# Sending the row sums from ScalarE's queue in two windows, and a second copy of the last rows for the scatter

## What was changed

In windows 0 and 1 the transfer of the sums is issued by ScalarE's instruction stream, right after the small work of the same step, and not by SyncE's; in windows 0 to 2 VectorE also waits for the previous store of the inverses before it overwrites them. For the last sequence (window 16, `w == NB`) ScalarE copies the normalised rows into a second tile, which lies in the memory of `v_sb`, once the attention is done with that; VectorE writes its last two columns, and the second eight scatters read the second tile, without waiting for the first eight and without the copy of the weights into `xn2`.

```diff
@@ -169,6 +169,8 @@
         turned = sb("turned", [P, CC, N])
         base = sb("base", [P, NT, C])
         h2 = sb("h2", [P, NT, C])
+
+        xn2_second = v_sb[:, :, :, :, :].rearrange("p g n h d -> p (g n h d)")[:, 0:NT * ROW].rearrange("p (n c) -> p n c", c=ROW)
 
         b_v_wide = h2[:, 0, :].rearrange("p (c n) -> p c n", c=CC)
         stat2 = sb("stat2", [P, NT, 6])
@@ -262,6 +264,8 @@
         slots_s = sem("slots_s")
         sent = sem("sent")
         second_s = sem("second_s")
+        copied_s = sem("copied_s")
+        second_at_s = sem("second_at_s")
         zeroed = sem("zeroed")
         ROUTE1, ROUTE2 = 26, 8
         LOADS = 8
@@ -348,7 +352,8 @@
                                 wait(sp, wide_in, 16 * i)
                                 wait(sp, on_s, w * G + lu // 2 * 2 - 1 + nh)
                                 wait(sp, heads_in, 16 * HG * i)
-                                sp.dma_start(sums[:, :], oT[HD:P:32, nh, :]).then_inc(sums_in, 16)
+                                if not 0 <= w < 2:
+                                    sp.dma_start(sums[:, :], oT[HD:P:32, nh, :]).then_inc(sums_in, 16)
                                 for h in range(HG):
                                     at = 64 * (lu % 2) + HD * h
                                     sp.dma_start(heads[at:at + HD, nh, :], oT[32 * h:32 * h + HD, nh, :]).then_inc(heads_in, 16)
@@ -495,13 +500,16 @@
                             if k == 0 and n == 0:
                                 wait(pool, slots_s, w * 3)
                                 pool.wait_ge(zeroed, 16 * (BLOCKS + 1))
+                            elif n == 0 and w == NB:
+                                pool.wait_ge(copied_s, 1)
+                                pool.wait_ge(second_at_s, 2)
                             elif n == 0:
                                 wait(pool, sent, (w * 2 - 1) * (16 * NT))
                                 pool.tensor_copy(xn2[:, :, C + 1], weight2[:, :, 1]).then_inc(second_s, 1)
                                 wait(pool, second_s, w)
                             for n in range(n, n + 1 if t < WIN - 1 else NT):
                                 pool.indirect_dma_start(dram["slots"], bass.IndirectOffsetOnAxis(ap=slot_at[:, n, k:k + 1], axis=0),
-                                                        xn2[:, n, :], None, bounds_check=SLOTS - 1, oob_is_err=False).then_inc(sent, 16)
+                                                        (xn2_second if w == NB and k == 1 else xn2)[:, n, :], None, bounds_check=SLOTS - 1, oob_is_err=False).then_inc(sent, 16)
 
                 pool.wait_ge(consts, CONSTS)
                 windows(window)
@@ -573,6 +581,18 @@
                                 wait(act, sums_in, 16 * ((u - 1) * 2 + nh + 1))
                                 act.activation(oT[:, nh, :], o_ps[:, :], ACT.Copy).then_inc(oT_s, 1)
                         empty_small(t, w, flags)
+                        if w == NB and t == RANK_AT - 2:
+                            act.wait_ge(av_s, NB * G * NT * 2)
+                            act.wait_ge(xn2_s, NB * NT)
+                            act.activation(xn2_second[:, :, 0:C], xn2[:, :, 0:C], ACT.Copy).then_inc(copied_s, 1)
+                        if 0 <= w < 2:
+                            for lu, nh in halves_of_heads(t, HEADS_AFTER):
+                                if here(flags, lu):
+
+                                    i = (w * G + lu) * 2 + nh
+                                    act.wait_ge(oT_s, i + 1)
+                                    wait(act, inverse_s, i)
+                                    act.dma_start(sums[:, :], oT[HD:P:32, nh, :]).then_inc(sums_in, 16)
                         if w < 0 and t == QK_AT[g] + 8 and here(flags, g + 2):
 
                             u = w * G + g + 2
@@ -675,8 +695,14 @@
                         dve.tensor_scalar(slot_at[:, :, :], slot[:, :, :], float(SLOTS), None, ALU.add).then_inc(slots_s, 1)
                         dve.tensor_copy(xn2[:, :, C], token[:, :]).then_inc(slots_s, 1)
                         dve.tensor_copy(xn2[:, :, C + 1], weight2[:, :, 0]).then_inc(slots_s, 1)
+                        if b == NB - 1:
+                            dve.wait_ge(av_s, NB * G * NT * 2)
+                            dve.tensor_copy(xn2_second[:, :, C], token[:, :]).then_inc(second_at_s, 1)
+                            dve.tensor_copy(xn2_second[:, :, C + 1], weight2[:, :, 1]).then_inc(second_at_s, 1)
                     elif at == 4:
                         dve.wait_ge(slots_s, b * 3 + 3)
+                        if b == NB - 1:
+                            dve.wait_ge(second_at_s, 2)
                         dve.tensor_scalar(token[:, :], token[:, :], float(N), None, ALU.add).then_inc(route2, 1)
                         dve.wait_ge(route2, k + 8)
 
@@ -716,6 +742,8 @@
                         for lu_heads, nh in halves_of_heads(t, INVERT_AFTER):
                             if here(flags, lu_heads):
                                 dve.wait_ge(sums_in, 16 * ((w * G + lu_heads) * 2 + nh + 1))
+                                if 0 <= w < 3:
+                                    wait(dve, inverse_out, 16 * ((w * G + lu_heads) * 2 + nh))
                                 dve.reciprocal(inverse[:, :], sums[:, :]).then_inc(inverse_s, 1)
                         if prv and (t - 3 in OUT_AT or t == OUT_AT[-1] + 4):
                             n = OUT_AT.index(t - 3) if t - 3 in OUT_AT else NT
```

## The computation

```python
h = table[tokens] + bias                                   # 16 x 1024 x 256
a = layernorm(h)
q, k, v = split(a @ w_qkv.T + b_qkv)                       # 16 heads of 16
attn = softmax(q @ k.T * HEAD_DIM ** -0.5)                 # 1024 x 1024 per head
h = h + (attn @ v) @ w_out.T + b_out
x = layernorm(h)
probs = sigmoid(x @ gate_w.T)                              # 16 experts, top 2
slot = expert * capacity + rank_in_expert                  # beyond capacity: dropped
padded = zeros(E * capacity, 256).at[slot].set(x_rep)      # capacity 2560
out_padded = gelu(padded @ w1[e]) @ w2[e]
h = h + sum over k of out_padded[slot_k] * weight_k
```

## The kernel as it stood

| | value |
|---|---|
| median of 3 runs | 4371.88 us (4366.06 to 4371.88) |
| the profiled execution: its own time | 4365.6 us |
| the profiled execution: span | 4363.9 us |
| mean granted TensorE clock | 0.976 of full |
| TensorE busy (PE) | 4185.3 us, 96% |
| VectorE busy (DVE) | 3392.4 us, 78% |
| ScalarE busy (ACT) | 2956.5 us, 68% |
| GpSimd busy (POOL) | 1703.8 us, 39% |

### One profiled run, no edit

How to read it: one execution, slowest core, us unless ns; L and a number is a source line. 1 busy time by engine, 2 the same in 40 slices (tenths; PEclk the granted TensorE clock), 3 DMA queues, 4 the chain that set the end, 5 groups by cost and what they waited for, 6 DMA issues and landing times. The chain is left out here.

```text
span 4363.9 us, 76621 instructions
## 1 busy us (share of the span) xinstructions
PE 4185.3 (96%) x28276; PEld 2150.0 (49%) x28276; DVE 3392.4 (78%) x6498; ACT 2956.5 (68%) x5554; POOL 1703.8 (39%) x1412
## 2 busy tenths in 40 slices
PE   6999999999999999999999999999994999999998
PEld 3333333333333333433333333333332999999997
DVE  6778889898989889898989898898972554555543
ACT  0777877878787878778787878778782444444443
POOL 2213334333334343333334343343222455555555
PEclk6989999999999999999999999999997999999999
DMA  3777335332343233333333333343311556555564
GB/s 67 167 169 180 76 55 85 52 71 42 63 54 62 43 61 57 59 53 52 62 53 63 44 61 48 59 62 51 52 29 49 93 107 109 105 109 98 107 110 64
DMA packets 268038, 327.61 MB, mean 75 GB/s; under 512 B 64529, under 2 KB 216849, under 8 KB 267665
## 3 DMA queue, kind: packets, MB, share of 16 engines
q1 hardware_dynamic: 202576, 256.98, 31.2%
q0 software_dynamic: 64512, 64.16, 10.3%
q10 hardware_dynamic: 576, 1.57, 0.3%
HBM read 94.01 MB, written 136.38 MB: 53 GB/s over the span
## 5 line engine op out<-in xcount | busy, mean ns | idle before, releaser
L709 DVE TENSOR_REDUCE half_max<-s_ps 128x1 f32<-128x512 f32 x4096 | 2596.0, 683 | 340.1 <-PE s_ps L859 327.0
L592 ACT ACTIVATE probs<-s_ps 128x512 f32<-128x512 f32 x4096 | 2221.0, 598 | 614.4 <-PE s_ps L866 586.2
L859 PE MATMUL s_ps<-k_stack,q_stack 48*128 48x512 f32 x4096 | 1561.0, 460 | 53.9 <-DVE half_max L709 32.6
L866 PE MATMUL s_ps<-q_stack,k_stack 50*128 50x512 f32 x4096 | 1546.6, 454 | 10.0 <-DMA k_stack<-qk_part 9.7
L866 PEld LDWEIGHTS s_ps<-q_stack,k_stack 50*128 50x128 f32 x4096 | 642.3, 186 | 1155.1 <-ACT probs L592 912.1
L892 PE MATMUL o_ps<-probs,v_sb 128*32 128x512 f32 (+1 forms) x10624 | 1165.0, 511 | 9.1 <-ACT oT L574 6.5
L999 POOL DMA_INDIRECT out_rows<-y,token_of x320 | 524.1, 1638 | 470.3 <-DMA out_rows<-y,token_of 203.2
L859 PEld LDWEIGHTS s_ps<-k_stack,q_stack 48*128 48x128 f32 x4096 | 632.1, 188 | 131.6 <-DVE half_max L709 110.4
L441 POOL TENSOR_TENSOR qk_part<-qk_full,qk_part 128x512 fp32r<-128x512 f32 x128 | 163.7, 1279 | 1057.2 <-ACT qk_part L531 1057.2
L1044 ACT ACTIVATE hid_full<-hid_ps 128x512 f32<-128x512 f32 x320 | 191.4, 598 | 543.3 <-PE hid_ps L1119 543.3
L1131 PE MATMUL y_ps<-w,hid 128*128 128x256 f32 x3840 | 479.6, 285 | 0.0
(11 more groups left out here) (127 smaller groups left out, 2761.1 us busy)
## 6 DMA issues: line engine op xcount, KB each, us to landing
q_stack<-qk_part SPq DMA_DIRECT2D x384, 128.0 KB, 6.9
k_stack<-qk_part SPq DMA_DIRECT2D x372, 128.0 KB, 7.3
slot_rows<-empty SPq DMA_DIRECT2D x80, 516.0 KB, 6.8
rows<-slot_rows SPq DMA_DIRECT2D x80, 516.0 KB, 4.5
heads<-oT SPq DMA_DIRECT2D x512, 32.0 KB
inverse_wide<-inverse_sums SPq DMA_DIRECT2D x128, 128.0 KB
out_rows<-h SPq DMA_DIRECT2D x16, 1024.0 KB, 4.4
w_raw<-in_w SPq DMA_DIRECT2D x32, 512.0 KB, 5.9
```

Source lines behind the costliest of these rows:

```text
L592: act.activation(probs[(t // 2) % 2][:, 2 * hp + i, :], s2_ps[:, ((w * WIN + t) * 2 + i) % RING, :], ACT.Exp, scale=HD ** -0.5).then_inc(e ...
L709: dve.tensor_reduce(half_max[u % 2][:, at, step % 2:step % 2 + 1], s1_ps[:, (u * SC + step * 2 + i) % RING, :], AX.X, ALU.max).then_inc(s1 ...
L859: pe.matmul(s1_ps[:, block % RING, :], q_stack[gb][at:at + KQ, pair * N + n * P:pair * N + n * P + P], k_stack[gb][at:at + KQ, cols:cols + ...
L866: pe.matmul(s2_ps[:, block % RING, :], k_stack[g][at:at + KS, hp * N + mt * P:hp * N + mt * P + P], q_stack[g][at:at + KS, cols:cols + 512 ...
```

## Timing with the edit

Faster: a run takes 0.81% less time than it did.

The changed kernel takes 4337.71 us (median of 4 runs, 4335.02 to 4340.99), the kernel before 4371.88 us; the ratio is 0.9919, with a 95% interval of 0.9905 to 0.9933. The profiled executions differ by 29.2 us in their spans (4363.9 and 4334.7).

The account below looks back on a forecast made before the run. TensorE, busy 99% in steady windows with VectorE close behind, was taken to bound the kernel. Terms 16 + 2 - 3 - 1 + 1.85 gave 16 us less: 4356 us from 4371.9, range 4345 to 4368.

Parts of the forecast that it names:

- The stops themselves: Windows 0 and 1, slot writes: TensorE's 19.9 us behind VectorE's waits for the sums should mostly go, 16 us less.
- The clock: TensorE's granted clock, which fell after such stops, might return a little more, about 2 us less.
- Window 0: Windows 1 to 3 exceed steady ones by 11.1 us; the rest of the waits was put in window 0.
- ScalarE's issues: Sixteen issues of the sums on ScalarE, some 0.6 us each, with slack in most steps: 3 us of cost.
- Transfers closer together: Heads, inverses and writes stay on SyncE and come closer together; waits for the stacks may take back 1 us.
- The scatter: At the end, the second scatter starts at the 1.28 us cadence: 1.85 us saved on the path into the experts.
- The way to the other side: Shared DMA engines hold the sums, VectorE still waits, ScalarE's issues block 5 us each: 4385 us; slower given 0.06.

## Looking back

### Why the prediction was right in its mechanism and too small

**The main cause of the outcome.** In the two windows in which the slots are written, VectorE stopped in its instruction order for the small transfer of the row sums, 19.4 us in six waits, and TensorE stopped behind it for 19.9 us; TensorE's granted clock then fell to its lower level for some microseconds. With the waits gone, 1.2 us left, the two windows take 393.8 us instead of 424.7. That is 30.9 us, about all of the difference between the two traces (29.2) and most of the 34 us between the medians. The sums' new queue alone brought the time to 4340.5 us, and inverting the sums of each first half three steps later, with the queue as it was, to 4342.1 us. So it is the place of the wait in VectorE's order that costs, and either bringing the data earlier or asking for it later removes it.

**The stops themselves: forecast 16 us, about right.** TensorE's standing in the two windows fell from 23.4 to 6.3 us, 17.1 less, all its waits taken together.

**The clock: forecast about 2 us, the step that failed.** The prediction said that "a little more may return, about 2 us". What the two windows gained beyond the 17.1 us of standing is 13.8 us; the granted clock's shortfall went from 32 to 12 us in them, which is enough to hold it. When 16 stops were put into steady windows by 3.4 us of extra work on VectorE each, TensorE stood for 56.9 us and the windows grew by 126.5: a stop cost 7.9 us, over twice its length, with the granted clock at 0.90 to 0.91. With the clock at 0.50 behind one of these stops, a step took 2.6 us against a mean of 1.55, and the time went to the end, since TensorE is busy 99% of a steady window. With 1.15 us of extra work in each place the cost was 2.7 us each. The Trainium skill ("TensorE: Matmul & The Clock Gate", section "HAM oscillation — how this bites in real kernels") prices time under the throttle at half of its duration. By that rule the four windows with the long stops, 924 us at a mean of 0.907, lose an estimated 86 us. The trace's 126.5 - 56.9 = 70 us agrees in size; part of the low clock fell into the standing time, where it costs nothing more (0.79 over the 3.1 us of the stop that ended at 1001.70).

**Window 0: not priced.** The forecast took the excess of windows 1 to 3, 11.1 us, as a check, and left "the rest of the waits" to window 0 without reading how long window 0 had been. It took 215.7 us, 17.6 more than a steady one, so the two windows together were 28.5 us above two steady ones by the trace of the kernel before: nearly the whole gain was there to be read. Even that yardstick is low, since undisturbed these two windows are shorter than steady ones: they took 389.0 us together with the sums' queue changed alone, against 396.

**ScalarE's issues: forecast 3 us of cost, measured none.** An issue there takes 0.54 us (median). With 112 more of them, in the other fourteen windows, the kernel took 4339.4 us against 4337.7. Where the slots are written they were not priced apart, but the kernel that has none of them and only inverts later was no faster, 4342.1 us.

**Transfers closer together: forecast 1 us, perhaps too low.** TensorE's waits for the stacks between 100 and 530 us went from 1.4 to 3.0 us. The longest of them was followed by the low clock:

```profile
334.93 0.79 PE L894 MATMUL s_ps<-q_stack,k_stack 50*128 50x512 f32 x1 [2.54 <-DMA k_stack<-qk_part]
...
335.00:350.00 15.00, 15.00 (x61) 6.42 (x61) 9.20 (x20) 6.86 (x14) 0.46 (x2) 0.56 0.69 207
```

With the sums' queue changed alone, that wait was 0.8 us, the clock stayed at 1.00 there, and window 1 took 191.8 us instead of 197.7. Going by that difference, this one stop cost some 6 us in the profiled execution of the changed kernel; how often it happens was not measured.

**The scatter: forecast 1.85 us, seen.** The pause between the two halves went from 3.13 to 1.29 us. From the last scatter of the first half to the end of the span it is 1025.5 to 1025.8 us in three kernels with the pause and 1022.7 to 1023.2 in three without it, 2.7 us less. In the total time of the kernel with this change alone it can't be told from none, ratio 0.9988 (0.9974 to 1.0002).

**The way to the other side: it did not come.** The prediction feared that the shared DMA engines would hold the sums and ScalarE's issue would block for 5 us. The sums did take as long to land from either queue, but the issue did not block. The third transfer of the sums in window 0 and the inversion that waited for it, before and then after:

```profile
193.89 5.20 SPq L351 DMA_DIRECT2D sums<-oT  x1
...
206.10 0.34 DVE L719 RECIPROCAL inverse<-sums 64x32 f32<-64x32 f32 x1 [3.60 <-DMA sums<-oT]
```

```profile
185.22 0.54 ACTq L595 DMA_DIRECT2D sums<-oT  x1
...
193.16 0.34 DVE L747 RECIPROCAL inverse<-sums 64x32 f32<-64x32 f32 x1 [0.77 <-DMA sums<-oT]
```

From the end of the issue to the inversion it is 7.0 us from SyncE's queue and 7.4 from ScalarE's, so the DMA engines were no quicker for the new queue. What it spared is the issue, 0.54 us instead of 5.20, and in one place before also 5.4 us before the issue began (the copy to `oT` had ended at 298.87, the issue began at 304.23). "DMA: Bandwidth & Descriptors" in the Trainium skill (section "Issuing engines are not separate DMA queues") states that transfers of all issuing engines run on the same 16 DMA engines and interleave; the 7.0 and 7.4 us agree with that.

**What stays open.** Why the clock falls after one short stop and not after another is not shown. It also makes equal waits cost unequal time: the kernel with only the scatter changed had the same six waits of VectorE as the kernel before (19.6 and 19.4 us), but windows 0 and 1 took 430.8 us in it and not 424.7, at a granted clock of 0.91 and not 0.93. That this is also why the kernel before varied more (4364 to 4397 us over 24 runs in three sets, where the changed one had 4335 to 4341 in four runs) is likely but not shown.

### What to carry to other kernels

Measure what an episode costs by the length of the stretch against an undisturbed one, over the whole of the episode, and not only by adding up its waits: where the waiting engine has no slack, the sum of its waits leaves out what the clock costs after them. A stop of TensorE cost over twice its own length in steady windows here, and about 1.6 times (30.9 us for 18.9 us of waits less) where the slots are written. So a few microseconds of wait on an engine that feeds it are worth removing even if they happen six times in a run. And where an engine waits in order for a transfer that a busy period makes late, asking for it later does as well as sending it by another queue.

### What the runs showed of the hardware that was not expected

- The granted clock fell behind 8 of 16 stops of TensorE of 0.8 to 1.5 us: none of the four of 0.8, four of the eight of 1.3, all four of 1.5. Its mean was 0.95 to 0.98 over windows with four such stops each, and 1.00 in the window behind them. Behind stops of 3.1 to 3.8 us it fell in 16 cases of 16.
- A small transfer's issue from SyncE took 3.54, 5.20, 5.25 and 4.61 us in the four longest cases of windows 0 and 1, where the queue also wrote blocks of 516 KB, against 0.59 in quiet windows, while ScalarE issued the same transfer in 0.54 us (median of 15, the longest 1.11) in the windows with these writes. With the sums gone from SyncE's queue its next transfers took part of the delay: four issues of the heads took 6.28 us in all, against 3.18 behind the blocked sums and 2.5 in quiet places.
